# Division ahead of statistics on VectorE, and two scalings moved one step earlier on ScalarE

### Which function is being tuned?

```python
h = h + attention(layernorm(h))
# attention, per sequence (128 x 128), 8 heads of 16:
x = layer_norm(inputs, ln1_g, ln1_b)
xn = layer_norm(x, ln2_g, ln2_b)
q, k, v = jnp.split(xn @ W_qkv.T, 3, axis=-1)
ac = jnp.einsum('bhqd,bhkd->bhqk', q + pos_bias_u, k)
bd = rel_shift(jnp.einsum('bhqd,khd->bhqk', q + pos_bias_v, p))
attn = softmax((ac + bd) / sqrt(16))
out = jnp.einsum('bhqk,bhkd->bqhd', attn, v)
return out @ W_out.T + b_out
```

### What was edited?

On VectorE the division of the step before now stands directly behind the maximum of every step; the statistics of the layer norms (steps 1, 2, 6 and 7) follow it. On ScalarE the scaling of the second half of the next round's sequences, four activations in step 2, is split: two follow copy_x in step 1, two stay in step 2.

```diff
--- before.py
+++ after.py
@@ -1140,12 +1140,15 @@
 
                 @block.scalar
                 def _(act):
+                    def apply_rows(first, count):
+                        for b in range(first, first + count):
+                            last = act.activation(Xn[:, b, :], Y[:, b, :], ACT.Identity, scale=rs[:, 1, b:b + 1], bias=nb[:, b:b + 1])
+                        return last
+
                     def apply_x(g, half):
                         act.wait_ge(s_pow, g * 2 + 2)
                         after(act, s_xtp, g * 2 + half - 1)
-                        for b in range(4 * half, 4 * half + 4):
-                            last = act.activation(Xn[:, b, :], Y[:, b, :], ACT.Identity, scale=rs[:, 1, b:b + 1], bias=nb[:, b:b + 1])
-                        last.then_inc(s_xn, 1)
+                        apply_rows(4 * half, 4).then_inc(s_xn, 1)
 
                     def copy_x(g, half):
                         act.wait_ge(s_xtp, g * 2 + half + 1)
@@ -1245,6 +1248,8 @@
                             exponentials(g, b)
                             if more and b == 1:
                                 copy_x(g + 1, 0)
+                                after(act, s_xtp, (g + 1) * 2)
+                                apply_rows(4, 2)
                             if b in (2, 5) and (b + AHEAD < GB or more):
                                 copy_f(*later(g, s, b + AHEAD))
                             if earlier and b == 2:
@@ -1260,8 +1265,10 @@
                             if isinstance(g, int) and g == NG - 1 and b == 6:
                                 act.wait_ge(s_tp, 1)
                                 act.activation(XFT[:, :], psum[0][:, :], ACT.Copy).then_inc(s_ft, 1)
-                            if more and b in (0, 2):
-                                apply_x(g + 1, b // 2)
+                            if more and b == 0:
+                                apply_x(g + 1, 0)
+                            if more and b == 2:
+                                apply_rows(6, 2).then_inc(s_xn, 1)
                             if b not in (2, 5) and (b + AHEAD < GB or more):
                                 copy_f(*later(g, s, b + AHEAD))
 
@@ -1432,16 +1439,16 @@
                         for b in range(GB):
                             if b + 1 < GB or before(g, NG - 1):
                                 add_scores(*later(g, s, b + 1))
-                            if more_2 and b in (1, 2):
-                                norm_h(g + 2, s, b - 1)
-                            if more_2 and b in (6, 7):
-                                norm_y(g + 2, b - 6)
                             if b:
                                 divide(g, b - 1)
                             elif earlier:
                                 divide(g - 1, GB - 1)
                             if earlier and b in (0, 4):
                                 residual(g - 1, 1 - s, b // 4)
+                            if more_2 and b in (1, 2):
+                                norm_h(g + 2, s, b - 1)
+                            if more_2 and b in (6, 7):
+                                norm_y(g + 2, b - 6)
                             if more_2 and b in (3, 4):
                                 scale_h(g + 2, s, b - 3)
                             if isinstance(g, int) and g == NG - 2:
```

### What does the profiler show before the change?

How to read it: one execution, slowest core, us unless ns; L and a number is a source line. 1 busy time by engine, 2 the same in 40 slices (tenths; PEclk the granted TensorE clock), 3 DMA queues, 4 the chain that set the end, 5 groups by cost and what they waited for, 6 DMA issues and landing times. The chain is left out here.

```text
span 1428.8 us, 22913 instructions
## 1 busy us (share of the span) xinstructions
PE 1107.2 (77%) x7819; PEld 628.2 (44%) x7819; DVE 1069.9 (75%) x2550; ACT 736.3 (52%) x1104; POOL 468.7 (33%) x303
## 2 busy tenths in 40 slices
PE   5688688800001889989998899888998799999998
PEld 2333333300001455655665555565565544444443
DVE  4789999989996478777878888877788555555541
ACT  5533323300000577777777777777776344444443
POOL 0000000000001266667666666666765311111110
PEclk9899989955555699999999999999999999999999
DMA  3211211014444388888888888889899544444431
GB/s 117 70 60 60 118 59 59 0 44 163 168 166 140 115 240 240 256 263 254 251 255 249 247 259 247 254 255 263 248 282 265 163 138 147 148 150 146 148 120 50
DMA packets 215713, 245.64 MB, mean 172 GB/s; under 512 B 15565, under 2 KB 197325, under 8 KB 214093
## 3 DMA queue, kind: packets, MB, share of 16 engines
q1 hardware_dynamic: 215629, 244.48, 55.5%
HBM read 134.75 MB, written 105.50 MB: 168 GB/s over the span
## 5 line engine op out<-in xcount | busy, mean ns | idle before, releaser
L865 POOL TENSOR_TENSOR S_all<-S_all,mx 128x1024 f32<-128x1024 f32 x128 | 242.7, 1896 | 224.7 <-DVE mx L1331 224.7
L1183 ACT ACTIVATE FS<-bank 128x1024 f32<-128x1024 f32 x128 | 145.5, 1136 | 107.4 <-PE bank L973 105.9
L973 PE MATMUL bank<-KTm,QU 32*128 32x256 f32 x1024 | 182.1, 428 | 21.0 <-PE bank L973 20.7
L973 PE MATMUL bank<-Pm,QV 32*128 32x256 f32 x1024 | 185.2, 435 | 3.5 <-DVE S_all L1327 2.3
L1327 DVE TENSOR_TENSOR S_all<-bank,BD 128x1024 f32<-128x1024 f32 x128 | 156.5, 1222 | 37.7 <-PE bank L973 35.3
L1331 DVE TENSOR_REDUCE mx<-S_all 128x8 f32<-128x1024 f32 x128 | 156.2, 1220 | 4.4
L1636 ACT ACTIVATE HG<-bank,c 128x512 f32<-128x512 f32 x128 | 87.7, 686 | 123.3 <-PE bank L1575 120.1
L837 POOL MEMSET mhalf<- 128x8 f32 x1 | 0.1, 104 | 447.5 <-POOLq L190 447.5
L1189 ACT ACTIVATE PT<-bank 128x1024 f32<-128x1024 f32 x128 | 131.0, 1023 | 26.7 <-PE bank L1025 24.3
L1025 PE MATMUL bank<-ident,S_all 128*128 128x128 f32 x1024 | 136.4, 276 | 6.6 <-POOL S_all L865 5.5
L1025 PEld LDWEIGHTS bank<-ident,S_all 128*128 128x128 f32 x1024 | 114.4, 141 | 44.8 <-issue 44.5
(11 more groups left out here) (207 smaller groups left out, 2305.0 us busy)
## 6 DMA issues: line engine op xcount, KB each, us to landing
f_dram<-FS SPq DMA_DIRECT2D x128, 516.0 KB, 4.3
BD<-f_dram SPq DMA_DIRECT2D x128, 512.0 KB, 5.3
Hr<-h_dram SPq DMA_DIRECT2D x32, 512.0 KB, 5.5
kk_dram<-KK SPq DMA_DIRECT2D x6, 2056.0 KB, 6.3
KK<-kk_dram SPq DMA_DIRECT2D x6, 2056.0 KB, 9.1
h_dram<-late SPq DMA_DIRECT2D x16, 512.0 KB, 3.6
Hx<-h_dram SPq DMA_DIRECT2D x16, 512.0 KB, 6.3
h_dram<-Hr SPq DMA_DIRECT2D x16, 512.0 KB, 6.2
```

The costliest lines, as they stand in the source:

```text
L865: pool.tensor_tensor(S[b % 4][:, :, :], S[b % 4][:, :, :], mx[:, b % 4, :].unsqueeze(2).to_broadcast([128, HEADS, N]), ALU.subtract).then_ ...
L973: return pe.matmul(bank[:, 2 * r * N:2 * (r + 1) * N], left[rows, :], right[rows, :, :], start=True, stop=True)
L1183: act.activation(FS[b % 4][:, :, 1:N + 1, :].rearrange("p a c z -> p a z c"), psum[0][:, :].rearrange("p (a z c) -> p a z c", a=HEADS // 2 ...
```

### How fast was the old version?

| | |
|---|---|
| median of 3 runs | 1433.18 us (1429.0 to 1434.24) |
| profiled execution | 1430.66 us, span 1428.8 us |
| TensorE busy over the span | 1107.2 us (77%) |
| VectorE busy | 1069.9 us (75%) |
| ScalarE busy | 736.3 us (52%) |
| GpSimd busy | 468.7 us (33%) |
| 700 to 1000 us (attention): TensorE, VectorE, ScalarE, GpSimd busy | 270.61, 243.14, 232.34, 193.69 us |
| the same stretch: granted TensorE clock, DMA share | 1.00, 0.87 |

### What was expected?

TensorE was taken to bound the attention stretch on average, with VectorE leading in steps 2 to 5 of each round. 10 us won less 4 us lost gave 6 us won, 1427 us, range 1416 to 1436.

### Faster or slower?

New time over old: 1.0114, so slower.

The changed kernel takes 1446.41 us (1445.58 to 1448.24), the kernel before in the same measurement 1432.6: ratio 1.0114, interval 1.0099 to 1.0129. It is slower. The spans of the two profiled executions are 1428.8 and 1444.8 us.

What follows compares the result with a forecast made beforehand.

Steps and rivals of the forecast that it cites:

- The wait of 0.72 us in step 7: Step 7: weighted sums wait for a division behind statistics; putting the division first wins 14 x 0.72 = 10 us.
- The waits of TensorE in steps 2 and 3: Steps 2 and 3: 0.19 us for a division, 1.12 us for ScalarE's copy; gain counted as nothing.
- The division in step 2 leaves VectorE idle for 0.3 us: Step 2: with the division first, VectorE idles until the transposed sums end; 14 x 0.3 = 4 us lost.
- The sum: Whole kernel: 10 us won in step 7, 4 us lost in step 2; 6 us won, 1427 us.
- The way to slower that was named: Step 7's wait returns elsewhere, step 2's gap stays, ScalarE's earlier scalings delay a copy: 1438 us; slower given 0.09.

### Why was the prediction wrong?

The kernel was forecast to become 6 us faster, 1427 us; it became 14 us slower by the medians, 1446.41 against 1432.6.

**The main cause of the slower time.** A small operation of VectorE is held by GpSimd's bias addition: it takes 2.07 us in place of 0.51 us. With the division in front of the statistics of step 2, VectorE's 128 x 8 multiply-add starts 0.76 us later behind the start of the row maximum (799.73 - 796.26 against 790.80 - 788.09 us): the division takes about 0.5 us, and it waits 0.23 us for TensorE's transposed sums. That moves the operation out of the last 0.5 us of GpSimd's centring into GpSimd's bias addition of 2.37 us, which follows at once. It is held until that addition ends, in all 14 rounds that have it. The next addition of position scores (the sum of the next sequence) stands behind it in VectorE's stream, and in this stretch the round waits for VectorE. So the distance from the start of the sum ahead of it to the start of that next sum, the length of step 2, grows from 4.87 to 6.73 us. Three runs show it from three sides. With that one division put back behind the statistics the changed kernel took 1418.74 us; with the bias addition cut to 8 columns, and VectorE untouched, 1419.99 us, the operation at 0.17 us; and the old kernel with that one division moved alone took 1455.16 us, 25 us more than before, where 14 x 1.86 = 26 us were worked out.

The Trainium skill, page "SBUF — State Buffer", section "SBUF: two separate sides", says that GpSimd's operations and some of VectorE's (those in a 2-port performance mode, or with two inputs in SBUF against a GpSimd operation that reads SBUF) share a pair of ports by an exclusive lock: whichever starts first holds it for the whole instruction, and the other is blocked fully. The trace agrees on the blocking: 799.73 + 2.07 us on VectorE and 799.41 + 2.37 us on GpSimd end 0.02 us apart. That the multiply-add runs in such a mode, and so that this lock is what holds it, no run here shows.

**Step by step.**

- *The wait of 0.72 us in step 7 goes and reaches the end, 14 x 0.72 = 10 us.* Right. The wait is gone, and steps 7 and 0, across the end of the round, are shorter by 0.33 + 0.38 = 0.71 us between the starts of VectorE's sums; 14 x 0.71 = 10 us. With the collision removed the changed kernel is 11 to 12 us faster than before, of which ScalarE's scalings alone give 2. That the wait in step 7 is what counted is read from where the time went: the order in steps 1, 6 and 7 was always changed together.
- *The waits of TensorE in steps 2 and 3 are worth nothing, since VectorE and GpSimd lead there.* Right to within 2 us. With ScalarE's scalings moved alone, the wait for its copy fell from 1.12 to 0.3 us, a wait of 0.6 us for VectorE's sum took its place, and the round stayed at 39.62 us (1428.06 against 1430.09 us over all).
- *The division in step 2 leaves VectorE idle for 0.3 us, 14 x 0.3 = 4 us lost.* This is the step that failed. The idle time was right, 0.23 us. But it was counted as the whole price of the new order in step 2. What else the later start of the operations behind the division would meet on another engine was not asked. The price was 1.86 us a round, six times the term: 0.23 us of idle time, 2.07 - 0.51 = 1.56 us of the multiply-add held by GpSimd's bias addition, and 0.07 us besides; 14 x 1.86 = 26 us.
- *The sum.* With the two measured terms it is 14 x (1.86 - 0.71) = 16 us slower, and the spans differ by 16.0 us; that they meet so closely is partly luck. The 14 rounds together grew by 18.6 us, 1.9 of it in two rounds where TensorE's granted clock stood at 0.50 for about 3.4 us; the round behind them was 1.5 us shorter, and the first sum came 0.8 us earlier.
- *The way to slower that was named: a new wait in step 7, the gap in step 2, and a copy held back on ScalarE.* Of it only the gap came, 0.23 us. No wait stands in step 7 in place of the old one, and the wait for ScalarE's copy fell from 1.12 to 0.59 us. It was not the way that the loss came.

The sign could have been read before. In the kernel before, the operation took 0.51 us for 128 x 8 numbers, while the like operation of step 7, with one constant in place of two, took 0.16 us:

```profile
817.41 0.16 DVE L1299 TENSOR_SCALAR powbase<-mv 128x8 f32<-128x8 f32 x1
```

Three times as long as its twin, and ending with a GpSimd operation, it was already waiting for GpSimd, as the 0.17 us with the small bias addition showed later; and GpSimd's next operation was 2.39 us long.

### What carries over to other kernels?

Before moving work on VectorE by half a microsecond, look in the timeline at what GpSimd runs at the new start: a tiny operation can be held there for the rest of a GpSimd instruction, as here for 1.9 us. An operation whose duration varies with its place, for the same shape, was the mark of it here: such a wait stands inside the busy time and not among the waits. And a price found for one move should be carried on to everything that stands behind it in the same stream, above all in the stretch that this engine leads.

### What did the runs show of the hardware?

- One VectorE operation, a multiply-add with two constants over 128 x 8 fp32 in SBUF, took 0.17 us with GpSimd idle, 0.51 us when it started 0.48 us before the end of a GpSimd tensor operation, and 2.07 us when it started 0.32 us behind the start of one of 2.37 us.
- Other VectorE operations are held too: in step 4 of the kernel before, the first of four scalings over 128 x 128 fp32 took 1.10 us, the three behind it 0.33 us each; it started at 802.34 us and ended at 803.44, the centring beside it ran from 801.47 to 803.37. The kernel after shows the same 1.10 us.
- Not every VectorE operation is held: in the changed kernel four statistics operations ran from 798.16 to 799.02 us while the centring ran from 797.56 to 799.46, and ended 0.44 us before it.
- Two GpSimd operations that followed each other without a gap did not hold the VectorE operation to the end of the second: in the kernel before it ended at 791.31 us, 0.03 us behind the end of the centring, though the trace has the bias addition's start at 791.24; its 504 to 511 ns in all 14 rounds say the same.
